# One pipeline by sequence, with probabilities turned on VectorE, in an attention and feed-forward kernel

**Trace summary.** The page is one execution under the profiler, slowest core; times in us unless marked ns, Lnnn a source line. Parts: engine busy times, 40 slices in busy tenths (PEclk is TensorE's granted clock), DMA queues, the critical chain, the costliest instruction groups (busy, mean ns, idle before and its releaser), DMA issues.

```text
span 442.7 us, 6809 instructions
## 1 busy us (share of the span) xinstructions
PE 396.4 (90%) x2266; PEld 288.3 (65%) x2266; DVE 274.9 (62%) x990; ACT 211.0 (48%) x693; POOL 154.2 (35%) x185
## 2 busy tenths in 40 slices
PE   5576767779999999969999999979999999999996
PEld 2544432658867666748877766758877666788884
DVE  6567782599777975196757975186757864353112
ACT  1566671346676763223576763214576763233000
POOL 3454450071245562061245562062245511010330
PEclk9589996899999999999999999989999999999999
DMA  5960110224110101334110101334100000341001
GB/s 181 375 245 1 31 30 6 95 97 143 50 54 1 54 2 55 108 135 144 47 55 2 54 1 53 108 121 159 49 27 0 26 0 25 118 142 49 24 25 47
DMA packets 27314, 32.52 MB, mean 73 GB/s; under 512 B 2192, under 2 KB 20752, under 8 KB 27152
## 3 DMA queue, kind: packets, MB, share of 16 engines
q1 hardware_dynamic: 26560, 32.00, 21.5%
q10 hardware_dynamic: 720, 0.10, 0.1%
HBM read 27.89 MB, written 4.19 MB: 72 GB/s over the span
## 4 chain that ended last, share of the span: by engine, by line
PE 71%; DVE 9%; issue 6%; POOL 5%; DMA 4%; ACT 4%; SPq 0%; ACTq 0%; POOLq 0%; DVEq 0%
PE bank L758 25%; PE bank L739 22%; PE bank L712 11%; PE bank L681 4%; PE bank L705 3%; PE bank L672 3%; ACT probs L397 3%; DMA w_raw<-in_w_t 2%; DVE w_lo L541 2%; POOL qk_sin L292 1%; DVE w_hi L539 1%; PE bank L657 1%; PE bank L693 1%; POOL qk_cos L299 1%; POOL qk_roped L305 1%
## 5 line engine op out<-in xcount | busy, mean ns | idle before, releaser
L739 PE MATMUL bank<-x_t,w_hi 128*128 128x512 f32 x256 | 103.2, 403 | 13.6 <-DVE w_lo L541 11.5
L397 ACT ACTIVATE probs<-probs,minus_max 128x128 f32<-128x128 f32 x256 | 99.1, 388 | 29.7 <-DVE minus_max L495 29.6
L758 PE MATMUL bank<-w_hi,hidden 128*128 128x512 f32 x256 | 104.3, 407 | 0.0
L739 PE MATMUL bank<-x_t,w_lo 128*128 128x512 f32 x256 | 101.8, 398 | 0.0
L758 PE MATMUL bank<-w_lo,hidden 128*128 128x512 f32 x256 | 100.1, 391 | 0.0
L408 ACT ACTIVATE hidden<-bank,bias 128x512 f16<-128x512 f32 x64 | 44.0, 688 | 89.0 <-PE bank L739 88.9
L328 POOL CAST hidden<-hidden 128x512 fp32r<-128x512 f16 x64 | 45.6, 717 | 110.1 <-ACT hidden L408 83.0
L495 DVE CUSTOM_DVE_ANT_0 probs<-bank,causal 128x128 f32<-128x128 f32 x256 | 56.4, 287 | 23.1 <-issue 23.1
L739 PEld LDWEIGHTS bank<-x_t,w_hi 128*128 128x128 f32 x256 | 49.2, 192 | 26.8 <-DVE w_lo L541 12.0
L712 PE MATMUL bank<-w_out,mixed_t 128*128 128x512 f32 x128 | 60.2, 615 | 3.2 <-DVE mixed_t L513 3.2
L758 PEld LDWEIGHTS bank<-w_hi,hidden 128*128 128x128 f32 x256 | 48.1, 188 | 19.6 <-issue 10.8
(11 more groups left out here) (66 smaller groups left out, 446.2 us busy)
## 6 DMA issues: line engine op xcount, KB each, us to landing
w_raw<-in_w_t SPq DMA_DIRECT2D x40, 512.0 KB, 3.4
x_ring<-in_x SPq DMA_DIRECT2D x16, 256.0 KB, 2.8
out<-x_ring SPq DMA_DIRECT2D x16, 256.0 KB, 2.0
ctx_ring<-in_ctx SPq DMA_DIRECT2D x16, 64.0 KB, 2.4
w_out<-in_w_out_t SPq DMA_DIRECT2D x1, 1024.0 KB, 9.4
qk_sin<-in_q_norm_w SPq DMA_DIRECT2D x1, 256.0 KB, 3.7
bias<-in_bias SPq DMA_DIRECT2D x1, 256.0 KB, 7.0
qk_sin<-in_k_norm_w ACTq DMA_DIRECT2D x1, 64.0 KB, 4.2
```

Source lines behind the costliest of these rows:

```text
L397: nc.scalar.activation(row, row, ACT.Exp, bias=minus_max[:, h:h + 1], scale=-1.0, accum_out=prob_sum[:, h:h + 1]).then_inc(exped, 1)
L739: last = nc.tensor.matmul(ps_ffn[f % 2][:, :], half[:, u, k, c * P:(c + 1) * P], x_t[:, k, :], start=(k == 0 and half is w0_hi), stop=(k = ...
L758: last = nc.tensor.matmul(ps_ffn[t % 2][:, :], hidden[:, c % HIDDEN_RING, f % CHUNK, :], half[:, f * D:(f + 1) * D], start=(f == 0 and hal ...
```

**Starting point.**

| what | value |
|---|---|
| median of three executions | 447.54 us |
| the profiled execution: its time, its span | 444.6 us, 442.7 us |
| TensorE (PE) busy | 396.4 us (90%) |
| VectorE (DVE) busy | 274.9 us (62%) |
| ScalarE (ACT) busy | 211.0 us (48%) |
| GpSimd (POOL) busy | 154.2 us (35%) |
| PE busy in 0 to 25, 25 to 50, 50 to 75 us | 15.04, 17.05, 18.25 us |
| PE busy in 225 to 250, 250 to 275 us | 24.89, 24.98 us |
| granted TensorE clock in 0 to 25, 25 to 50, 50 to 75 us; in 250 to 275 us | 0.80, 0.93, 0.86; 1.00 |
| PE waits in `up` for the low half of W0 (DVE) | 11.5 us in 5 waits |
| PE waits in `scores` for the copied probabilities (DVE) | 6.6 us in 4 waits |

**Computes.**

```python
def _L0_xattn_ref(q, k, v, q_norm_w, k_norm_w, w_out):
    ...
    q = _rms_norm(q, q_norm_w)
    k = _rms_norm(k, k_norm_w)
    ...
    q = q * cos + _rotate_half(q) * sin
    k = k * cos + _rotate_half(k) * sin
    ...
    scores = jnp.einsum('bgnqd,bgkd->bgnqk', qg, k) * scale
    causal = jnp.tril(jnp.ones((T, T), bool))
    scores = jnp.where(causal, scores, jnp.asarray(-1e+30, scores.dtype))
    attn = jax.nn.softmax(scores, axis=-1)
    out = jnp.einsum('bgnqk,bgkd->bgnqd', attn, v)
    ...
    return out @ w_out.T

def _L0_ffn_ref(x, W0, bias0, W1, bias1):
    X = x.reshape(-1, H).astype(jnp.float16)
    D = jnp.dot(X.astype(jnp.float32), W0.T) + bias0
    D = jax.nn.gelu(D, approximate=False).astype(jnp.float16)
    E = jnp.dot(D.astype(jnp.float32), W1.T) + bias1
    return E.astype(jnp.float16).reshape(B, L, H)
x = x + jnp.tanh(g_xattn[0]) * _L0_xattn_ref(_layernorm(x, axis=-1), ctx_512, ctx_512, ...)
x = x + jnp.tanh(g_ffn[0]) * _L0_ffn_ref(_layernorm(x, axis=-1), ...)
```

**Modification.**

- The order is by sequence through the whole kernel (`first_period`, `period`). Up to five sequences have their attention before the first `up`, and each later `up` stands behind the attention of one sequence of the next team. The down units are laid out anew (`units_in`).
- The probabilities are no longer transposed as a whole on TensorE and copied from PSUM by VectorE and ScalarE. VectorE turns them in blocks of 32 by 32 (`turn_probs`), from SBUF to SBUF. The values are then applied with 40 matmuls of a 32 by 32 tile and 128 columns per sequence (ten causal block pairs by four groups), from keys loaded a second time in blocks (`load_keys`), where there were 4 matmuls of 512 columns.
- W0 is split by single blocks of 128 columns through a ring of four, with a ring of three for the raw pairs.
- The low half of W1 and the second norm's product move from VectorE to GpSimd; one rope product writes straight to its result.
- Nine warm-up matmuls instead of five.

```diff
+KEYS_RING = 3
 PAIRS = FC // 2
-W0_RING = 2
+RAW_RING = 3
+W0_RING = 4
...
+def units_in(f):
+
+
+    if f <= TILES:
+        return 0, 0, 0, 0, 0
+    if f > SEQS - TILES:
+        return ((2, 4, 1, 1, 1), (1, 5, 1, 1, 1), (1, 4, 1, 2, 0))[f - (SEQS - TILES + 1)]
+    return ((2, 4, 1, 1, 1), (1, 4, 1, 1, 1), (1, 4, 1, 1, 1), (1, 4, 1, 1, 0))[(f - 1) % TILES]
...
+        def value_banks(f):
+
+            first = FRONT if f < TILES else 0
+            return ps[:, first:first + BLOCKS, 0:PER_GROUP * BLOCK]
...
+            def load_keys(b):
+                u = b % KEYS_RING
+                if b >= KEYS_RING:
+                    sp.wait_ge(values_applied, b - KEYS_RING + 1)
+                for i in range(BLOCKS):
+                    view = ctx[b, 0:(i + 1) * BLOCK, :].rearrange("(k p) d -> p k d", p=BLOCK)
+                    sp.dma_start(keys_ring[i * BLOCK:(i + 1) * BLOCK, u, 0:i + 1, :], view).then_inc(keys_landed[u], 16)
...
+            def normalise_x2(b):
+                u = b % 2
                 pool.wait_ge(x2_radicand_made, b + 1)
-                nc.gpsimd.tensor_tensor(x2_rnorm[:, b % 2:b % 2 + 1], x2_radicand[:, b % 2:b % 2 + 1],
-                                        minus_half[:, 0:1], ALU.pow).then_inc(x2_rnorm_made, 1)
+                nc.gpsimd.tensor_tensor(x2_rnorm[:, u:u + 1], x2_radicand[:, u:u + 1], minus_half[:, 0:1], ALU.pow)\
+                    .then_inc(x2_rnorm_made, 1)
+                pool.wait_ge(x2_rnorm_made, b + 1)
+                if b >= 2:
+                    pool.wait_ge(x2_transposed, b - 1)
+                nc.gpsimd.tensor_scalar(x_normed[:, u, :], x_tile(b), x2_moments[:, u, 0:1], x2_rnorm[:, u:u + 1],
+                                        ALU.subtract, ALU.mult).then_inc(x2_normed, 1)
+
+            def split_w1_lo(n):
+                part = slice(n * W1_PART * D, (n + 1) * W1_PART * D)
+                pool.wait_ge(w1_hi_done, n + 1)
+                nc.gpsimd.tensor_tensor(w1_lo[:, part], w1_raw[:, part], w1_hi[:, part].bitcast(FP32),
+                                        ALU.subtract).then_inc(w1_split, 1)
...
+                    normalise_x2(TILES - 2)
+                    normalise_x2(TILES - 1)
+                    widen(f)
+                else:
+                    if t and f + 1 < SEQS:
+                        rope(f + 1)
+                    first = TILES * (t + 1)
+                    last = t == TILES - 1
+                    unpack_hidden(team, () if last else (first,))
+                    normalise_x2(f - 1)
+                    unpack_hidden(team, () if last else (first + 1,))
+                    widen(f)
+                    unpack_hidden(team, () if last else (first + 2,))
+                    if not last and f + 2 < SEQS:
+                        inverse_roots(f + 2)
+                    unpack_hidden(team, () if last else (first + 3,))
...
+                if up_behind(f) is not None:
+                    team = up_behind(f)
+                    inverse_roots(f + 2)
+                    rope(f + 2)
+                    if team == 0:
+                        for n in range(W1_PARTS):
+                            split_w1_lo(n)
+                    unpack_hidden(team, range(HIDDEN_RING))
...
+            def turn_probs(f, groups):
+                for g in groups:
+                    if g == 0 and f:
+                        dve.wait_ge(values_applied, f)
+                    dve.wait_ge(exped, HEADS * f + PER_GROUP * (g + 1))
+                    nc.vector.transpose(probs_t[:, g, :], probs_of(f)[:, g * D:(g + 1) * D]).then_inc(probs_turned, 1)
...
+            def divide(f):
+                dve.wait_ge(values_applied, f + 1)
+                dve.wait_ge(inv_copied, f + 1)
+                nc.vector.tensor_tensor(mixed_t[:, :].rearrange("p (n b q) -> p b n q", b=BLOCKS, q=BLOCK),
+                                        value_banks(f).rearrange("p b (n q) -> p b n q", q=BLOCK),
+                                        inv_sum_t[:, :].rearrange("p (n b q) -> p b n q", b=BLOCKS, q=BLOCK),
+                                        ALU.mult).then_inc(divided, 1)
...
+            def split_w0(s):
+                p, u = s // 2, s % W0_RING
+                raw = w0_raw[:, p % RAW_RING, :, s % 2 * P:(s % 2 + 1) * P]
+                if s % 2 == 0:
+                    dve.wait_ge(w0_landed[p % RAW_RING], 16 * (p // RAW_RING) + 16)
+                if s >= W0_RING:
+                    dve.wait_ge(hidden_summed, s - W0_RING + 1)
+                nc.vector.tensor_copy(w0_hi[:, u, :, :], raw).then_inc(w0_hi_done, 1)
+                dve.wait_ge(w0_hi_done, s + 1)
+                nc.vector.tensor_tensor(w0_lo[:, u, :, :], raw, w0_hi[:, u, :, :].bitcast(FP32), ALU.subtract)\
+                    .then_inc(w0_split, 1)
...
+            def first_period(f):
+                mask_and_max(f + 1, (0,))
+                turn_probs(f, (0,))
+                mask_and_max(f + 1, (1,))
+                turn_probs(f, (1,))
+                mask_and_max(f + 1, (2,))
+                turn_probs(f, (2,))
+                add_attention(f - 1)
+                turn_probs(f, (3,))
+                invert(f)
+                sum_x2(f - 1)
+                mask_and_max(f + 1, (3,))
+                variance_x2(f - 1)
+                if f + 3 <= TILES + 1:
+                    normalise(f + 3)
+                    if f + 3 == TILES:
+                        moments(f + 4)
+                divide(f)
+
+            def period(f):
+                t = (f - 1) % TILES
+                if t == 0:
+                    for s in range(FC * (f // TILES) + 1, FC * (f // TILES) + W0_RING):
+                        split_w0(s)
+                else:
+                    mask_and_max(f, (0, 1))
+                    if f + 1 < SEQS:
+                        normalise(f + 1)
+                    mask_and_max(f, (2, 3))
+                    finish_tile(f - TILES - 2)
+                turn_probs(f, (0, 1))
+                add_attention(f - 1)
+                sum_x2(f - 1)
+                variance_x2(f - 1)
+                turn_probs(f, (2, 3))
+                invert(f)
+                divide(f)
+                if t < TILES - 1 and f + 2 < SEQS:
+                    moments(f + 2)
...
-            def transpose_probs(b):
-                for g in range(GROUPS):
-                    pe.wait_ge(exped, HEADS * b + PER_GROUP * (g + 1))
-                    for n in range(PER_GROUP):
-                        h = g * PER_GROUP + n
-                        last = nc.tensor.transpose(ps_scores[g][:, n * P:(n + 1) * P], probs[:, h * P:(h + 1) * P],
-                                                   ident[:, :])
-                    last.then_inc(probs_transposed, 1)
...
+            def apply_values(f):
+                u = f % KEYS_RING
+                pe.wait_ge(probs_turned, GROUPS * (f + 1))
+                pe.wait_ge(keys_landed[u], 16 * BLOCKS * (f // KEYS_RING + 1))
+                if f < TILES:
+                    pe.wait_ge(q_copied, f + 3)
+                    pe.wait_ge(k_copied, f + 3)
+                    if f >= 2:
+                        pe.wait_ge(x2_copied, f - 1)
+                    pe.wait_ge(inv_copied, f + 1)
+                for k in range(BLOCKS):
+                    for i in range(k, BLOCKS):
+                        for g in range(GROUPS):
+                            rows, heads = slice(i * BLOCK, (i + 1) * BLOCK), slice(g * HD, (g + 1) * HD)
+                            turned = probs_t[rows, g, :].rearrange("p (n k q) -> p n k q", k=BLOCKS, q=BLOCK)
+                            last = nc.tensor.matmul(value_banks(f)[heads, i, :], keys_ring[rows, u, k, heads],
+                                                    turned[:, :, k, :], start=(k == 0), stop=(k == i))
                 last.then_inc(values_applied, 1)
...
+            def first_period(f):
+                scores(f + 1)
+                if f:
+                    project(f - 1)
+                transpose_qk(f + 2)
+                if f >= 2:
+                    transpose_x2(f - 2)
+                transpose_inv_sum(f)
+                apply_values(f)
+
+            def period(f, unit):
+                team, units = (f - 1) // TILES - 1, units_in(f)
 
                 def fill(unit, n):
-                    for _ in range(n if team else 0):
-                        down(team - 1, unit)
+                    for _ in range(n):
+                        down(team, unit)
                         unit += 1
                     return unit
 
-                if f is not None and not early(f):
-                    transpose_qk(f)
-                if b is not None:
-                    transpose_probs(b)
-                    transpose_inv_sum(b, f)
-                unit = fill(unit, units_after(j)[0])
-                if f is not None and not early(f):
-                    scores(f)
-                if b is not None:
-                    apply_values(b, f)
```

(192 more changed lines are left out.)

407 lines of the change are left out of this document (160 added, 247 removed).

**After the run.** Run time went up by 15.7%.

The kernel after the change took 516.35 us (median of four executions, 515.5 to 517.74), against 447.87 us before. The ratio is 1.1575, with a 95% interval of 1.1505 to 1.1646: it is slower by 15 to 16%. In some executions of one and the same kernel the time comes out a few per cent longer, at a lower granted clock; the ratios here leave those out. The ratios of the experiments are to 13 executions of the kernel before that were made beside them (medians 447.27 and 446.94 us). The page of the profiled execution (517.74 us) begins with these lines: busy time by engine, and the granted TensorE clock in 40 slices of the span.

A forecast was written before the change was run, and what follows sets the result against it. TensorE was taken to bound the kernel from about 80 us, with waits inside each sequence's chain before that. The sum 78 + 239 + 97 + 13 + 5, and some 5 for W1 halves and tail, gave 437 us, range 421 to 456.

The forecast's parts named there:

- the stall of TensorE per period: Steady periods: VectorE's chain from scores to widened inverse sums, 11.3 us, exceeds TensorE's other work, about 9.8; some 1.5 us in nine periods, 13 us.
- the W1 half with the tail: W1 halves moved to GpSimd, plus the end of the kernel: some 5 us added to the time.
- five sequences in the time of four: First stage, before the first up matmul: masks and exponentials no longer wait for the previous sequence; 11 sequences follow, not 12.
- A turn on VectorE: Turning probabilities on VectorE: each turn estimated at 0.64 us, like a copy.
- the named danger: Strongest way to end slower: a VectorE turn takes twice a copy, 2.6 us more per sequence in fourteen periods, about 470 us.
- The value matmuls: Values on TensorE: 80 small matmul records per sequence at the scores' pitch of 0.037 us, 2.9 us.
- TensorE's work hardly changed by the swap: Per sequence, 1.91 us of probability transposes and 1.07 us of values go, 2.9 us of small matmuls come.
- waits for the low half of W0: TensorE's W0 waits: should fall from 11.5 us to some 5.
- the forecast's own price: Steady step of 13.42 us, less 4.7 for its five down units: attention costs 8.8 us per sequence.
- the forecast's other terms: Behind the first up: feed-forward matmuls 239 us, attention of 11 sequences 97, stalls 13, W0 waits 5, W1 halves and tail 5.

**Why the prediction was wrong.**

The kernel was forecast to take 437 us, about 2% less than the 447.9 us before, with a range of 421 to 456. It took 516.35 us, 15 to 16% more.

**The main cause.** The change put three things in the way of its own pipeline, and the forecast priced only the second, at some 5 us with the tail. (1) In the one DMA-issuing queue the loads of key blocks, which wait for this period's values (a period is one sequence's attention with its down units), stand before the store of a finished tile and the load of the next x. (2) The low half of W1 is subtracted on GpSimd beside VectorE's split of W0. (3) The second norm's product runs on GpSimd ahead of the widened inverse sums. Undone one by one they gave back 19.3, 17.2 and 19.5 us; undone together 67.1 us, and the kernel took 449.25 us, 1.0082 of before (1.0036 to 1.0127), with the rest of the change in place. That is 67.1 of the 68.5 us that the change lost. Reordering the first stage as well gave 438.92 us, 0.9712 of before (0.9616 to 0.9808). The waits cost twice. Of the 67.6 us between the two profiled spans, 37.3 are less waiting of TensorE and 30.3 are less busy time for the same 3,170 records, at a mean granted clock of 0.918 and not 0.861.

**Step that failed first: the stall of TensorE per period.** It was put at some 1.5 us in nine periods, from VectorE's own work between scores and inverse sums, 11.3 us. That count holds for what it counts: with the three edits undone the stretch from the end of the scores (171.3 us) to the transposes of the widened sums (182.20 us) is 10.9 us, and TensorE waits for 1.16 us. Behind the first up matmul there are nine such waits, 9.8 us in all, against the 13 forecast; in the changed kernel the waits of TensorE for GpSimd there add up to some 40 us. But the count left out what stands before VectorE's masks, and what GpSimd does ahead of the widening. In the changed kernel VectorE waited 37.9 us in all for x (3.7 with the order of issues put right), because the store that frees the buffer went out late, 12 us after its tile was ready in the period that was read. In GpSimd's program 5.3 us of rope, 0.55 us of inverse root and 2.08 us of product stand before the 0.57 us of widening; in the period that was read VectorE had the inverse sums at 298.54 us and the widening began at 300.58. The period was 24 to 26 us, and 16.4 us with the three edits undone. The Trainium skill says in *DMA: Bandwidth & Descriptors*, section "Anatomy of one DMA — SWDGE (gpsimd) path", that DMA engines do not wait on semaphores and that any such wait happens on the issuing sequencer before dispatch; the trace agrees: the store, ready at 294.1 us, was issued at 306.47, only after the key loads, which waited until 304.67.

**Second: the moves to GpSimd, put at some 5 us for the W1 half with the tail, and at nothing for the norm's product.** The product takes 2.08 us on GpSimd where VectorE took 0.74 us. The subtraction of a W1 part takes 2.55 us where VectorE took 1.29 us, and while it runs VectorE's cast of a W0 block takes 2.6 us and not 0.41, its subtraction 2.7 and not 0.69. Besides, GpSimd's casts of the hidden units come behind its last W1 part, and the first down matmul waited 5.2 us for them. The first up projection therefore took 46.8 us to the first down matmul; with the W1 half alone back on VectorE it took 32.0. The Trainium skill, *GPSIMD Engine Reference*, section 4.1 "Engine selection", has elementwise work on VectorE, with GpSimd about two times slower for two inputs, which agrees (2.55/1.29); it calls one input roughly line-rate, which the product of the norm does not bear out (2.8 times VectorE's time). Section 1 "Specifications" of that page of the Trainium skill has GpSimd share its SBUF interfaces with VectorE, and puts the contention on VectorE instructions with two SBUF inputs or in a two-port mode. VectorE's subtraction has two such inputs and agrees; the cast has one and stretched to 2.6 us as well, and no run here shows in which mode it ran.

**Third: five sequences in the time of four, in the stage ahead of the first up projection.** The first up matmul was expected at 78 us, against 80.6 before, and came at 101.8. The argument was that exponentials and masks of the next sequence no longer wait for the one before. They did wait: ScalarE's fourth group of exponentials stood behind the copy of the next queries, and VectorE's fourth turn behind the residual add, and both of these stand behind the projection. With the three edits undone, taking exponentials, turn and inverse first, and the second norm's product before that turn, moved the start from 105.1 to 91.8 us; the changed kernel's was 101.8. How much of it each of these moves gave was not separated. The rest may be partly the clock: TensorE was granted 0.64 to 0.69 of full speed from 25 to 100 us, against 0.86 to 0.93 from 25 to 75 us before. Its four projections there took 4.5 to 6.8 us each, 22 us in all; before, three took 3.7 us and one 6.0, 17 us in all. The scores took 2.09 us and, once, 1.17; before, two of four took 1.17. What the clock alone costs was not isolated.

**What was right, and what was luck.** A turn on VectorE takes 0.65 us, forecast 0.64, so the named danger (a turn of twice a copy) did not come. The value matmuls were put at 2.9 us per sequence; they take 1.50 us at full clock and 2.40 where the clock is half. TensorE's work hardly changed by the swap: it is busy for 393.6 us with the three edits undone and was for 396.4 before. Its waits for the low half of W0, 11.5 us before and forecast at some 5, were 7.1 us in the changed kernel and 0.7 with the three undone. The new order does pay in the steady part: with the three edits undone the three cycles, each from one up projection to the next, take 99.5, 95.0 and 86.2 us, 19 us less in all than 100.4, 99.4 and 100.0. One sequence's attention, 8.8 us by the forecast's own price, has only moved from them to the first stage, so some 10 us are gain. That the kernel with the three undone (449.25 us) comes within 12 us of the forecast is in part luck: its first stage takes 105.1 us where the forecast had 78, and all behind it 343.2 us where the forecast's other terms make 359.

**Why the three together give more than their sum.** The order of issues and the norm's product lie on one loop, so with one undone the other still sets the period: with the order of issues alone put right it fell from 24 to 26 us only to some 22. With fewer waits the granted clock is higher too: it is 0.78 to 0.88 in the windows of steady periods from 275 to 350 us of the changed kernel, and 0.93 to 1.00 in those of the kernel with the three undone. At half clock the matmuls that lie on the loop are longer (the values 2.40 us and not 1.50). How the 11 us divide between the two was not measured.

**What to carry to other kernels.**

When a pipeline is reordered, walk one period through every in-order list, the DMA-issuing queue and the small engine's as well, and ask at each wait what stands behind it: a load that waits for this period must not be issued before a store and load that the next period needs. Before moving elementwise work to GpSimd, price it twice: its own length on the chain, and what it does to the VectorE instructions beside it. An average of the busy share (GpSimd 40%, VectorE 57%) shows neither.

**What was not expected of the hardware.**

- A VectorE cast of 128x512 fp32 in SBUF took 2.6 us and not 0.41 while GpSimd ran two-input subtractions of 128x1024 of some 2.6 us each: as long as one of those, and six times its own length. The rope products on GpSimd just before (111.7 to 117.6 us) stretched the same two works less, to between 1.1 and 1.9 us.
- 80 matmul records of 32 by 32 tiles with 128 columns took 1.50 us at full clock, 19 ns each, half the pitch of the scores (1.17/32 = 37 ns, 32 by 128 tiles).
- In the first stage the granted clock was 0.64 to 0.69 with TensorE busy for 60 to 82% of 25 to 75 us; before it was 0.86 to 0.93 at 68 to 73%. The shares are not equal amounts of work, since a matmul of 512 columns is busy for 0.63 us at half clock and for 0.39 at full.
